# Two recurrences, a gated mixture of experts and a second LSTM on one core: identity made on VectorE, early rows apart, y loads ahead of a store, expert products moved

## The chip, the cores and the metric

One core of a Trainium2 chip runs the whole program. The metric is the time of one execution in device microseconds; the kernel before took 1410.42 us (median of 3, 1409.4 to 1414.86). Engines are called by the profile's names: PE is TensorE (PEld its weight loads), DVE VectorE, ACT ScalarE, POOL GpSimd, SP SyncE. A `q` behind a name (ACTq, SPq) is the queue on which that engine issues transfers.

## The reference

The input x has 8 sequences of 256 tokens with 256 features; cond has 8 rows of 256. Four residual layers follow one another:

```python
x = x + L0(x, cond)     # LSTM over 256 tokens, start state h = cond
x = x + L1(x, cond)     # plain recurrence h = tanh(x W + h U + b), start cond
x = x + L2(x, cond)     # 4 experts and a shared one, each gelu(x W1 + b1) W2 + b2
x = x + L3(x, cond)     # a second LSTM, start cond
# gate of L2: means of x over the whole sequence and its thirds, times gate_w, scaled by
# silu(cond) @ time_w; softmax, the best 2 of 4 experts, one weight per sequence and expert;
# expert 1 skips tokens 85..169, expert 2 skips tokens 0..84
```

The gate needs the mean over all tokens of L1's output, so L3 can't begin before L0 and L1 are through.

## The kernel before

**Passes.** Work is cut in steps of one token (all 8 sequences) and blocks of 32 tokens. Pass 1 runs L0's LSTM for 256 steps and, one step behind, L1's recurrence. Pass 2 runs L3's LSTM for 256 steps. In a step, PE multiplies the state (in two float16 parts of 128 x 8) by 32 weight tiles (`z_half<-h,wh`), DVE adds up (`zs`), ACT takes the tanh of the gates (`cell<-zs`, L956), DVE makes the new cell, ACT its tanh, DVE the new state, and the next step's products can begin. L1's recurrence adds 16 small products on PE (`z_rnn`) to a step of pass 1. `lay_xz` puts the input products of 8 steps into the state's banks with two wide products.

**Fill work.** While PE would wait for the next state it gets wide products of 128x256 in float32 (each of them two records in the trace): first L0's and L1's input products for later blocks (`bulk<-x,wx`; `early_products`), with the transposes of x ahead of them (`up<-ident,x_rows`, `transposes`), then the experts' products (`up<-x,up_w` and `down<-hid,down_w`; `expert_products`). A planner at the head of the function deals them out: `room(u)` says how many products unit u (a step, or one of the stretches between the passes) takes, at most 3 in pass 1 and 4 in pass 2, less what `other_products(u)` says is there already. ACT applies gelu and takes outputs, DVE takes the transposed x into `x1` (`take_xT`, L1269) and half of the input products (`take_fill`, L1277), each in the step that the planner names. SP's queue stores every expert output to DRAM (`store_experts`) and in pass 2 loads it back for the weighted sum (`load_expert`, `load_weighted`).

**Start.** SP loads x of block 0, Wh in halves, Wx and L1's weights. ACT's queue writes a row of one 1 and zeros to DRAM and reads it back with a shifted pitch as the identity matrix, and loads eight small tensors as rows of `rows`. PE turns the rows into columns (`vec`, L749), transposes x, multiplies cond by Wh (`first_h_product`), finds with DVE the largest weight (`max_row`, `max_spread`), from which the scales of the float16 parts come, and then makes block 0's input products (`x_product`, four fills of 4). `WARM_PRODUCTS` products of ones run before any data is there. The first gates (`first_gates`, L949) open step 0.

**Between the passes** (units `DRAIN` to `SECOND`, rooms 2, 4 and 5): the last step of L1's recurrence, the gate's logits (`logits`, 21 small products, of which the last eight need the last two states of the recurrences), expert products, start of L3's banks (`bulk<-first_h,ident`), the gate's chain of 18 small DVE operations up to `spread` (L1562), its broadcast to all partitions on PE, DVE's weighted sum of block 0 (`weigh`, L1589 and L1602) into `x2`, and L3's input products of block 0, first for half k = 0 of the features, then for k = 1. The weighted sum needs expert outputs loaded back from DRAM: SP issues those loads behind the last store of the middle.

**L3's preparation.** In steps 226 to 233 of pass 1 PE makes cond times L3's Wh (`first_h3`, two products of 128x8 in each step), and the planner gives these eight steps no expert products: `other_products` counts the two as 3.

## Time and profile before

| | |
|---|---|
| runs | 1409.4, 1410.42, 1414.86 us; median 1410.42 |
| the profiled execution | 1413.98 us, its span 1412.2 us |
| PE busy, PEld | 1314.3 us (93%), 1161.7 us (82%) |
| DVE, ACT, POOL busy | 1132.9 us (80%), 618.7 us (44%), 0.4 us |
| mean granted TensorE clock | 0.931 |
| chain that ended last, by engine | PE 84%, DVE 10%, ACT 3%, DMA 1% |
| pass 1, first gates to those of its last step | 31.26 to 703.63 us |
| between the passes | 703.63 to 734.14 us |
| pass 2 | 734.14 to 1402.81 us |

The page is read from the outside in: the span in slices shows a start of about 30 us with a busy DMA and a half-speed clock, two long even stretches, a notch between them near 710 us, and a tail in which PE has less to do. A busy share says little here, since PE is given fill work wherever it would wait; what a step costs is read from the distance of one operation that occurs once in it (ACT's `cell<-zs`, twice per step and merged to one row).

### The profile page before, as it was taken

The numbers are of one execution on the slowest core, as the hardware profiler recorded it, in microseconds if no ns is written. First come the engines' busy times: TensorE is split into PE (matmuls) and PEld (weight loads), VectorE is DVE, ScalarE is ACT, GpSimd is POOL, SyncE is SP. The second block draws the span as 40 slices with busy tenths as digits, with TensorE's granted clock in tenths as the row PEclk, the third lists the DMA queues.
The fourth block names the chain that finished last, engine by engine and source line by source line (L and its number), as shares of the span: only waits on it lengthen the run. The fifth ranks groups of instructions, "written<-read, shape, count | busy, mean of one in ns | idle before, by whom it ended". The sixth has DMA issues, their size and how long they took to land.

```text
span 1412.2 us, 60203 instructions
## 1 busy us (share of the span) xinstructions
PE 1314.3 (93%) x23836; PEld 1161.7 (82%) x23836; DVE 1132.9 (80%) x8292; ACT 618.7 (44%) x2734; POOL 0.4 (0%) x5
## 2 busy tenths in 40 slices
PE   7999999999999999999979999999999999986543
PEld 7888888888888988888868888888888888875443
DVE  4898888888888888888948878888787888878775
ACT  2444444444444444443414444444444445443332
POOL 0000000000000000000000000000000000000000
PEclk7999999999999999988989999999999999996555
DMA  3554120010101001100110010010101001010000
GB/s 95 166 179 148 62 100 3 19 48 11 48 10 48 11 10 55 40 3 10 40 60 17 10 62 10 19 46 10 55 10 47 25 19 53 10 54 10 9 3 9
DMA packets 30630, 58.04 MB, mean 41 GB/s; under 512 B 3384, under 2 KB 13452, under 8 KB 29580
## 3 DMA queue, kind: packets, MB, share of 16 engines
q1 hardware_dynamic: 29908, 54.03, 11.2%
q8 instruction: 186, 3.05, 0.9%
q14 instruction: 96, 0.79, 0.2%
q10 hardware_dynamic: 440, 0.17, 0.1%
HBM read 34.73 MB, written 19.46 MB: 38 GB/s over the span
## 4 chain that ended last, share of the span: by engine, by line
PE 84%; DVE 10%; ACT 3%; issue 1%; DMA 1%; ACTq 0%; SPq 0%; DVEq 0%
PE z_half L584 32%; PE down L584 19%; PE up L584 19%; PE bulk L584 7%; PE z_rnn L584 7%; ACT cell L956 2%; DVE zs L1195 2%; DVE h_seq L1219 2%; ACT tanh_c L963 1%; DVE prod L1201 1%; DVE o_scaled L1212 1%; DVE h L1224 1%; DVE cell L1207 1%; DVE h L1220 1%; DMA rows<-in_L_cond_sb_dram 0%
## 5 line engine op out<-in xcount | busy, mean ns | idle before, releaser
L584 PEld LDWEIGHTS z_half<-h,wh 128*128 128x128 f16 x16320 | 480.7, 97 | 158.2 <-DVE h L1224 97.8
L584 PE MATMUL z_half<-h,wh 128*128 128x16 f16 x16320 | 492.9, 170 | 71.0 <-DVE h L1224 69.0
L956 ACT ACTIVATE cell<-zs 128x32 f32<-128x32 f32 x1020 | 217.4, 229 | 567.9 <-DVE zs L1195 567.9
L1195 DVE TENSOR_REDUCE zs<-z_half 128x32 f32<-128x64 f32 x1020 | 215.2, 225 | 158.5 <-PE z_half L584 154.7
L584 PE MATMUL up<-x,up_w 128*128 128x256 f32 x1152 | 311.5, 393 | 0.0
L584 PE MATMUL down<-hid,down_w 128*128 128x256 f32 x1152 | 311.1, 393 | 0.0
L963 ACT ACTIVATE tanh_c<-cell 128x8 f32<-128x8 f32 x1024 | 213.6, 209 | 166.5 <-DVE cell L1207 126.4
L584 PEld LDWEIGHTS up<-x,up_w 128*128 128x128 f32 x1152 | 206.3, 191 | 21.4
L584 PEld LDWEIGHTS down<-hid,down_w 128*128 128x128 f32 x1152 | 205.9, 191 | 21.3
L1201 DVE SCALAR_TENSOR_TENSOR prod<-cell 128x16 f32<-128x16 f32 x1024 | 176.3, 172 | 51.0 <-ACT cell L956 4.0
L1224 DVE TENSOR_TENSOR h<-h_seq,h 128x8 f16<-128x8 f32 x1024 | 170.9, 167 | 9.6 <-DVE h L1220 0.7
L1207 DVE SCALAR_TENSOR_TENSOR cell<-prod 128x8 f32<-128x8 f32 x1024 | 170.6, 167 | 8.8
L1219 DVE TENSOR_TENSOR h_seq<-o_scaled,tanh_c 128x8 f32<-128x8 f32 x1024 | 171.3, 167 | 4.6 <-ACT tanh_c L963 3.0
L1212 DVE TENSOR_SCALAR o_scaled<-cell 128x8 f32<-128x8 f32 x1024 | 169.2, 165 | 0.2
L1220 DVE TENSOR_TENSOR h<-o_scaled,tanh_c 128x8 f16<-128x8 f32 x1024 | 163.5, 160 | 1.0 <-issue 0.7
L991 ACT ACTIVATE hid<-up,vec 128x256 f32<-128x256 f32 x288 | 118.5, 462 | 0.0
L584 PE MATMUL bulk<-x,wx 128*128 128x256 f32 x368 | 108.6, 423 | 6.6 <-DVE x L1602 6.6
L584 PE MATMUL z_rnn<-h,w 128*128 128x16 f16 x2048 | 88.8, 170 | 1.3 <-DVE h L1224 1.3
L584 PE MATMUL z_rnn<-rnn_h,w 128*128 128x16 f16 x2040 | 88.3, 169 | 0.0
L584 PEld LDWEIGHTS bulk<-x,wx 128*128 128x128 f32 x368 | 68.4, 204 | 14.1 <-issue 7.3
L584 PE MATMUL z_half<-xz,ident_z 128*128 128x256 f32 x256 | 72.2, 408 | 2.8 <-DVE zs L1195 1.7
L584 PEld LDWEIGHTS z_rnn<-h,w 128*128 128x128 f16 x2048 | 72.3, 96 | 2.1 <-issue 1.7
(188 smaller groups left out, 721.7 us busy)
## 6 DMA issues: line engine op xcount, KB each, us to landing
expert_out<-y SPq DMA_DIRECT2D x36, 256.0 KB, 2.0
x_products<-y SPq DMA_DIRECT2D x30, 256.0 KB, 2.2
wh<-expert_out SPq DMA_DIRECT2D x28, 256.0 KB, 5.7
xz<-x_products SPq DMA_DIRECT2D x6, 1024.0 KB, 5.0
up_w<-in_L_cond_ew_dram SPq DMA_DIRECT2D x4, 1024.0 KB, 7.7
down_w<-in_L_cond_ew_dram SPq DMA_DIRECT2D x4, 1024.0 KB, 7.9
x_rows<-in_x_dram SPq DMA_DIRECT2D x16, 128.0 KB
wx<-in_L_cond_Wx_dram SPq DMA_DIRECT2D x2, 1024.0 KB, 7.7
```

What stands on the lines that cost most here:

```text
L584: return nc.tensor.matmul(out_ap, lhsT, rhs, start=start, stop=stop, skip_group_check=True)
L956: nc.scalar.activation(cell[:, m, 1:1 + GATES].rearrange("p g b -> p (g b)"), zs[:, m].rearrange("p g b -> p (g b)"), ACT.Tanh, scale=gate ...
L963: nc.scalar.activation(tanh_c[:, m], cell[:, m, 0], ACT.Tanh, scale=0.5).then_inc(cell_tanh, 1)
L991: last = nc.scalar.activation(hid[:, q % 4, j * TOK:(j + 1) * TOK], up_ps[q % 2][:, j * TOK:(j + 1) * TOK], ACT.Gelu_apprx_tanh, bias=bias)
L1195: nc.vector.reduce_sum(zs[:, m], z_of(slot, m).rearrange("p g a b -> p g b a"), AX_X).then_inc(zs_ready, 1)
L1201: nc.vector.scalar_tensor_tensor(prod[:, m], cell[:, m, 2:4], 1.0, cell[:, m, 0:2], ALU.add, ALU.mult).then_inc(prod_ready, 1)
L1207: nc.vector.scalar_tensor_tensor(cell[:, m, 0], prod[:, m, 0], 0.5, prod[:, m, 1], ALU.mult, ALU.add).then_inc(cell_ready, 1)
L1212: nc.vector.tensor_scalar(o_scaled[:, m], cell[:, m, GATES], 1.0, H_SCALE / 2, ALU.add, ALU.mult).then_inc(o_ready, 1)
L1219: nc.vector.tensor_tensor(h_seq[:, slot, m], o_scaled[:, m], tanh_c[:, m], ALU.mult).then_inc(h_parts, 1)
L1220: nc.vector.tensor_tensor(h16[:, m, 0], o_scaled[:, m], tanh_c[:, m], ALU.mult).then_inc(h_parts, 1)
L1224: nc.vector.tensor_tensor(h16[:, m, 1], h_seq[:, slot, m], h16[:, m, 0], ALU.subtract).then_inc(h_ready, 1)
```

## The change

1. **Start.** The identity is made on DVE: 0 to 31 counted up along a row by doubling, transposed in squares of 32, compared with itself, four 32x32 compares on the diagonal. The round trip through DRAM goes. Three small tensors that the start needs are loaded first into `early_rows`, then x of block 0 (now on ACT's queue), then five others into `late_rows`, whose transpose is a second one after `max_spread(0)`. SP begins with Wh. `take_xT` of blocks 0 and 1 moves from DVE to ACT, block 1's transposes move from step 0 to the start, `max_row(1)` and `max_spread(1)` move one fill later, and ACT scales L1's weights before fill 2 instead of after step 0's cell.
2. **Planner.** Rooms of the middle are 5 and 6 in two units instead of 2, 4 and 5; the last step of pass 1 takes 3 products instead of 1; unit 0 of either pass takes none; steps 226 to 233 take up to 2 expert products. All later work moves up with them.
3. **Gate.** The logits are kept in bank `bulk1`, their 13 products from sums are issued before the last step's expert products, and all expert products of the middle stand behind the last logits product.
4. **SP.** The loads of block 0's expert outputs stand ahead of the stores of the middle. They wait only for the last state product of pass 1.
5. **DVE.** The last half block of x1 is finished after the weighted sum; the shared expert's addition is cut in two halves, the second one after half 0's sums begin.

```diff
@@ -54,8 +54,9 @@
 HALF_BLOCK = BLOCK // 2
 ROOM_FIRST = 3
 ROOM_SECOND = 4
-MIDDLE_ROOMS = (2, 4, 5)
-WARM_PRODUCTS = 12
+ROOM_LAST = 3
+MIDDLE_ROOMS = (5, 6)
+WARM_PRODUCTS = 10
...
@@ -127,13 +128,17 @@
     def other_products(u):
         if u < DRAIN:
             slot = u % BLOCK
-            return 2 * (slot % LAID == LAID - 1) + (slot % LAID == RNN_LAG) + 3 * (first_h3_at(u) is not None)
+            return 2 * (slot % LAID == LAID - 1) + (slot % LAID == RNN_LAG) + (first_h3_at(u) is not None)
         slot = (u - SECOND) % BLOCK
         return 2 * (x_products_3_at(slot) is not None) + 2 * (slot % LAID == LAID - 1) + (slot == 1)
 
     def room(u):
         if DRAIN <= u < SECOND:
             return MIDDLE_ROOMS[u - DRAIN]
+        if u == T - 1:
+            return ROOM_LAST
+        if u in (0, SECOND):
+            return 0
         return max((ROOM_FIRST if u < SECOND else ROOM_SECOND) - other_products(u), 0)
...
+
+    EARLY_ROWS = (("L0_b", GATES * HALVES), ("cond", B * HALVES), ("L1_b", HALVES))
+    LATE_ROWS = (("L3_b", GATES * HALVES), ("eb1", E * TILES), ("sb1", TILES), ("eb2", E * HALVES), ("sb2", HALVES))
...
@@ -468,7 +480,6 @@
                     sp.dma_start(x_rows[:, j, :], x[half * j:half * (j + 1), n * BLOCK:(n + 1) * BLOCK, :]
                                  ).then_inc(x_in, 16)
 
-            load_x(0)
             sp.dma_start(wh[:, 0], L0_Wh[0:P]).then_inc(wh_first_in, 16)
...
@@ -535,9 +546,6 @@
                     sp.wait_ge(wh3_split, 1)
                     sp.wait_ge(h0_z, 1)
                     sp.dma_start(wx[:], L3_Wx.rearrange("(k p) n -> p k n", p=P)).then_inc(wx_in, 16)
-            for s in range(DRAIN, SECOND):
-                store_experts(s)
...
@@ -563,6 +571,8 @@
             sp.wait_ge(z_ready, HALVES * z_before(T))
             load_expert(0, E)
             load_weighted(0)
+            for u in range(DRAIN, SECOND):
+                store_experts(u)
             for s in range(T):
                 n, slot = divmod(s, BLOCK)
...
@@ -744,9 +754,10 @@
             for n in range(WARM_PRODUCTS):
                 mm(up_ps[1][:, 0:P], ones[:], ones[:], True, True)
 
-            pe.wait_ge(rows_in, 16 * 8)
-            pe.wait_ge(ident_in, 16)
-            nc.tensor.transpose(up_ps[0][:, 0:NROWS], rows[0:NROWS, :], ident[0:NROWS, 0:NROWS]).then_inc(vec_ps, 1)
+            pe.wait_ge(early_rows_in, 16 * len(EARLY_ROWS))
+            pe.wait_ge(ident_ready, 4)
+            vec_bank = down_ps[:, VEC_AT:VEC_AT + NROWS]
+            nc.tensor.transpose(vec_bank[:, 0:NEARLY], early_rows[0:NEARLY, :], ident[0:NEARLY, 0:NEARLY]).then_inc(vec_ps, 1)
             transposes(0, up_ps[1])
...
+            pe.wait_ge(late_rows_in, 16 * len(LATE_ROWS))
+            late = NROWS - NEARLY
+            nc.tensor.transpose(vec_bank[:, NEARLY:NROWS], late_rows[0:late, :], ident[0:late, 0:late]).then_inc(vec_ps, 1)
             pe.wait_ge(wx_in, 16)
             pe.wait_ge(xT_ready, HALVES)
             for fill in range(FILLS):
                 for r in range(2 * HALVES):
                     x_product(start_banks[fill], fill, r, x1[:, 0:BLOCK], fill_ps, False)
-                if fill == 0:
+                if fill == 1:
+                    pe.wait_ge(vec_ready, 2)
                     max_row(1)
-                if fill == 1:
+                    transposes(1, up_ps[0])
+                if fill == 2:
                     max_spread(1)
             pe.wait_ge(w1_in, 32)
...
+
+            logits = bulk[1][0:B, 0:E]
+
+            def logits_of_sums():
+                pe.wait_ge(span_w_ready, 4)
+                pe.wait_ge(sums_ready, 1)
+                pe.wait_ge(last_sums_ready, 3)
+                mm(logits, ones[0:1, 0:B], gate_b_sb[0:1, :], True, False)
...
@@ -827,6 +857,9 @@
                     max_row(2)
                 if s == L3_STEP + 12:
                     max_spread(2)
+                if s == T - 1:
+                    pe.wait_ge(h0_copied, 1)
+                    logits_of_sums()
                 if s < T:
                     expert_products(s)
                 if lstm and slot % LAID == LAID - 1:
@@ -840,32 +873,18 @@
                             pe.wait_ge(xz_loaded, 32 * n)
                         lay_xz(1 - parity, 0, 0, z_before(s + 1))
 
-
...
             for slot in (BLOCK - 2, BLOCK - 1):
                 for k in range(HALVES):
                     mm(logits, h_seq[:, slot, k], span_w[:, 3, k], False, False)
-            expert_products(T)
             pe.wait_ge(rnn_tanh, T)
...
             last.then_inc(logits_ps, 1)
-            expert_products(T + 1)
-
-            pe.wait_ge(h0_copied, 1)
+            expert_products(DRAIN)
+
+            pe.wait_ge(logits_taken, 1)
             pe.wait_ge(zs_ready, HALVES * z_before(T))
...
             pe.wait_ge(spread_ready, 1)
             mm(z1[:, 2 * P:2 * P + E * B], ones[0:B, :], spread[:].rearrange("p e b -> p (e b)"), True,
                True).then_inc(wb_ps, 1)
-            expert_products(T + 2)
+            expert_products(DRAIN + 1)
...
-            act.wait_ge(seed_ready, 1)
-            act.dma_start(ident_dram, seed[:]).then_inc(seed_out, 16)
-            for name, src in (("L0_b", L0_b.rearrange("(j p) -> j p", p=P)),
-                              ("cond", cond_1024.rearrange("b (j p) -> (b j) p", p=P)),
...
-                act.dma_start(rows[ROWS[name]:ROWS[name] + src.shape[0], :], src).then_inc(rows_in, 16)
-                if name == "L3_b":
-
-                    act.wait_ge(seed_out, 16)
-                    act.dma_start(ident[:], ident_dram.rearrange("p n -> (p n)")[0:P * P].rearrange("(p n) -> p n", p=P)
-                                  ).then_inc(ident_in, 16)
+            def load_row(name, to, at, signal):
+                src = {"L0_b": L0_b.rearrange("(j p) -> j p", p=P),
...
+                act.dma_start(to[at:at + src.shape[0], :], src).then_inc(signal, 16)
+
+            for name, _ in EARLY_ROWS:
+                load_row(name, early_rows, ROWS[name], early_rows_in)
+            for j in range(XTILES):
+                half = B // XTILES
+                act.dma_start(x_rows[:, j, :], x[half * j:half * (j + 1), 0:BLOCK, :]).then_inc(x_in, 16)
+            for name, _ in LATE_ROWS:
+                load_row(name, late_rows, ROWS[name] - NEARLY, late_rows_in)
...
+            def take_xT(n, k, bank):
+                if k == 0:
+                    act.wait_ge(xT_ps, n + 1)
+            take_xT(0, 0, up_ps[1])
+            take_xT(0, 1, up_ps[1])
...
             for j in range(2):
                 take_fill(0, 0, j)
+            for k in range(HALVES):
+                take_xT(1, k, up_ps[0])
+            load_scale(gate_scale, 0)
+            act.wait_ge(scales_ready, 2)
+            for which in range(2):
+                nc.scalar.activation(w1_16[:, 0, which], w1[:, which], ACT.Identity, scale=up_scale[:, 1:2]
+                                     ).then_inc(first_high, 1)
             for j in range(2):
                 take_fill(0, 2, j)
-            load_scale(gate_scale, 0)
             act.wait_ge(dve_fill, dve_filled(0, 3))
             act.wait_ge(act_fill, act_filled(0, 2))
             act.wait_ge(cell_zero, 1)
             first_gates()
             lstm_cell(0)
-            act.wait_ge(scales_ready, 2)
-            for which in range(2):
-                nc.scalar.activation(w1_16[:, 0, which], w1[:, which], ACT.Identity, scale=up_scale[:, 1:2]
-                                     ).then_inc(first_high, 1)
...
-            nc.vector.memset(seed[:, 1:P + 1], 0.0)
-            nc.vector.memset(seed[:, 0:1], 1.0).then_inc(seed_ready, 1)
+
+            side = P // 4
+            nc.vector.memset(ident[:], 0.0).then_inc(ident_zero, 1)
+            nc.vector.memset(count_up[:, 0:1], 0.0).then_inc(counted, 1)
+            width, steps = 1, 1
+            while width < side:
+                dve.wait_ge(counted, steps)
+                nc.vector.tensor_scalar(count_up[:, width:2 * width], count_up[:, 0:width], float(width), None,
+                                        ALU.add).then_inc(counted, 1)
+                width, steps = 2 * width, steps + 1
+            dve.wait_ge(counted, steps)
+            nc.vector.transpose(place_of[:], count_up[:]).then_inc(counted, 1)
+            dve.wait_ge(counted, steps + 1)
+            dve.wait_ge(ident_zero, 1)
+            for q in range(4):
+                square = slice(q * side, (q + 1) * side)
+                nc.vector.tensor_tensor(ident[square, square], count_up[square, :], place_of[square, :],
+                                        ALU.is_equal).then_inc(ident_ready, 1)
             start_lstm()
...
+            take_vec(0, 0, NEARLY)
             dve.wait_ge(wh_first_in, 16)
             nc.vector.tensor_reduce(w_max_of[:, 0:1], wh[:, 0], AX_X, ALU.max, apply_absolute_value=True)
-            dve.wait_ge(vec_ps, 1)
-            nc.vector.tensor_copy(vec[:, 0:NROWS], up_ps[0][:, 0:NROWS]).then_inc(vec_ready, 1)
             dve.wait_ge(wh_in, 16)
...
-            take_xT(0, 0, up_ps[1])
-            take_xT(0, 1, up_ps[1])
+            halve_b(0, "L0_b")
             max_of_row(0)
-            dve.wait_ge(vec_ready, 1)
-            nc.vector.tensor_scalar(half_b[:, 0], columns("L0_b", HALVES * GATES), 0.5, None, ALU.mult)
-            nc.vector.tensor_scalar(half_b[:, 1], columns("L3_b", HALVES * GATES), 0.5, None, ALU.mult
-                                    ).then_inc(half_b_ready, 1)
             find_scales(0, find_power(0))
+            take_vec(1, NEARLY, NROWS)
+            halve_b(1, "L3_b")
...
-                if slot == BLOCK - 1:
+                if lstm and slot == BLOCK - 1 and not last_block:
...
 
-            end_x1(BLOCKS - 1, 1)
             chained = [3]
...
             dve.wait_ge(y_loaded[E], 16)
-            nc.vector.tensor_tensor(first.rearrange(flat), y_back[E].rearrange(flat), x1[:, 0:BLOCK].rearrange(flat),
-                                    ALU.add).then_inc(x2_base, 1)
+            add_shared(0)
             start_lstm()
...
                 weigh(k, 0)
+                if k == 1:
+                    add_shared(1)
...
+            start_x1(BLOCKS - 1, 1)
+            end_x1(BLOCKS - 1, 1)
             for fill in (1, 3):
```

SP's queue at the end of pass 1, `w` and `wh` being the memory into which expert outputs are loaded back. Before:

```order
L487 DMA expert_out<-y 128x512 x2
L537 DMA wx<-in_L_cond_Wx_dram 128x2x1024
L487 DMA expert_out<-y 128x512
L552 DMA w<-expert_out 128x512
L552 DMA wh<-expert_out 128x512 x6
```

and changed:

```order
L498 DMA expert_out<-y 128x512 x3
L548 DMA wx<-in_L_cond_Wx_dram 128x2x1024
L560 DMA w<-expert_out 128x512
L560 DMA wh<-expert_out 128x512 x3
L498 DMA expert_out<-y 128x512
```

The store stood ahead of the four loads of block 0 and now stands behind them.

PE between the passes, from the last step's first products on; `span_w` are the gate's weights, `first_h` L3's start. Before:

```order
L584 MATMUL down<-hid,down_w 128x256
L584 MATMUL z_rnn<-h,w_16 128x16 x8
L584 MATMUL z_rnn<-rnn_h,w_16 128x16 x8
L584 MATMUL z_rnn<-gate_b_sb,ones 8x4
L584 MATMUL z_rnn<-span_w,sums 8x4 x6
L584 MATMUL z_rnn<-span_w,last_sums 8x4 x6
L584 MATMUL z_rnn<-span_w,h_seq 8x4 x4
L584 MATMUL up<-x,up_w 128x256 x2
L584 MATMUL z_rnn<-span_w,rnn_h 8x4 x4
L584 MATMUL up<-x,up_w 128x256 x2
L584 MATMUL down<-hid,down_w 128x256 x2
```

and changed:

```order
L594 MATMUL bulk<-gate_b_sb,ones 8x4
L594 MATMUL bulk<-span_w,sums 8x4 x6
L594 MATMUL bulk<-span_w,last_sums 8x4 x6
L594 MATMUL down<-hid,down_w 128x256 x3
L594 MATMUL z_rnn<-h,w_16 128x16 x8
L594 MATMUL z_rnn<-rnn_h,w_16 128x16 x8
L594 MATMUL bulk<-span_w,h_seq 8x4 x4
L594 MATMUL bulk<-span_w,rnn_h 8x4 x4
L594 MATMUL up<-x,up_w 128x256 x4
L594 MATMUL down<-hid,down_w 128x256
```

No expert product stands between the last recurrence products and the last logits any more.

PE at the start, from the broadcast of the first scale (`z_rnn<-w_all`) to the first state products. Before:

```order
L584 MATMUL z_rnn<-w_all,ones 128x1
L584 MATMUL bulk<-x,wx 128x256 x4
L655 MATMUL down<-ident,w_max 1x128
L584 MATMUL bulk<-x,wx 128x256 x4
L584 MATMUL down<-w_all,ones 128x1
L584 MATMUL z_half<-x,wx 128x256 x8
```

and changed:

```order
L594 MATMUL z_rnn<-w_all,ones 128x1
L773 MATMUL down<-ident,late_rows 128x58
L594 MATMUL bulk<-x,wx 128x256 x8
L665 MATMUL down<-ident,w_max 1x128
L607 MATMUL up<-ident,x_rows 128x128 x4
L594 MATMUL z_half<-x,wx 128x256 x4
L594 MATMUL down<-w_all,ones 128x1
L594 MATMUL z_half<-x,wx 128x256 x4
```

The search for the second scale comes four wide products later on both of its visits to PE, and two transposes stand ahead of the last fills.

## Rows read from the trace of the kernel before

**Rows 1.** The page's first line.

```profile
span 1412.2 us, 60203 instructions
```

**Rows 2.** Timeline of ACT, steps 64 and 224 of pass 1, 1 and 196 of pass 2 (start us, us, operation, idle before).

```profile
203.67 0.43 ACT L956 ACTIVATE cell<-zs 128x32 f32<-128x32 f32 x2 [0.95 <-DVE zs L1195]
...
618.58 0.43 ACT L956 ACTIVATE cell<-zs 128x32 f32<-128x32 f32 x2 [1.32 <-DVE zs L1195]
...
738.03 0.43 ACT L956 ACTIVATE cell<-zs 128x32 f32<-128x32 f32 x2 [2.72 <-DVE zs L1195]
...
1248.72 0.43 ACT L956 ACTIVATE cell<-zs 128x32 f32<-128x32 f32 x2 [1.45 <-DVE zs L1195]
```

**Rows 3.** The chain that ended last, the start (start us, us, what).

```profile
5.84 6.12 DMA rows<-in_L_cond_sb_dram
12.00 0.40 PE up L749
12.40 0.85 PE up L597 x4
...
20.42 3.71 PE bulk L584 x8
```

**Rows 4.** Transfers by issuing line (KB each, median us from issue to landing).

```profile
wh<-in_L_cond_Wh_dram SPq DMA_DIRECT2D x2, 512.0 KB, 6.9
...
w<-in_L_cond_Wh_dram SPq DMA_DIRECT2D x1, 256.0 KB, 9.3
...
ident<-ident_rows ACTq DMA_DIRECT2D x1, 64.0 KB, 7.2
```

**Rows 5.** Windows, the start: busy PE, PEld, DVE, ACT, POOL; granted clock, DMA share, GB/s.

```profile
22.00:23.00 1.00, 1.00 (x3) 0.81 (x3) 1.00 (x2) 1.00 (x3) 0.00 (x0) 0.50 0.00 0
...
25.00:26.00 1.00, 1.00 (x7) 0.85 (x5) 0.98 (x2) 0.01 (x1) 0.00 (x0) 1.00 0.07 16
```

**Rows 6.** Timeline, the first steps of pass 1, and DVE before step 17.

```profile
32.34 1.32 ACT L1062 ACTIVATE w<-w,up_scale 128x512 f16<-128x512 f32 x2
...
40.36 2.91 PE L584 MATMUL bulk<-x,wx 128*128 128x256 f32 x6
...
77.97 0.58 DVE L1269 COPY x<-up 128x256 f32<-128x256 f32 x1
```

**Rows 7.** Windows, step 228 of pass 1 (columns as in rows 5).

```profile
628.00:629.50 1.50, 1.50 (x50) 1.50 (x48) 1.36 (x10) 0.44 (x2) 0.00 (x0) 0.50 0.00 0
```

**Rows 8.** Timeline of ACT, the gates of step 235 of pass 1.

```profile
650.46 0.43 ACT L956 ACTIVATE cell<-zs 128x32 f32<-128x32 f32 x2 [2.72 <-DVE zs L1195]
```

**Rows 9.** Timeline, from the last gates of pass 1 to step 1 of pass 2.

```profile
703.63 0.43 ACT L956 ACTIVATE cell<-zs 128x32 f32<-128x32 f32 x2 [0.59 <-DVE zs L1195]
...
710.10 0.15 DVE L1529 TENSOR_TENSOR gs<-z_rnn,mod 8x4 f32<-8x4 f32 x1 [2.75 <-PE z_rnn L584]
...
712.61 0.24 DVE L1562 SCALAR_TENSOR_TENSOR spread<-gs,ident 8x32 f32<-8x32 f32 x1
...
717.14 0.32 SPq L487 DMA_DIRECT2D expert_out<-y  x1
...
721.07 0.17 DVE L1573 COPY wb<-z_rnn 128x32 f32<-128x32 f32 x1
...
734.14 0.35 ACT L949 ACTIVATE cell<-xz 128x32 f32<-128x32 f32 x2 [0.98 <-ACT xz L1098]
```

**Rows 10.** Windows between the passes (columns as in rows 5).

```profile
708.00:710.00 2.00, 2.00 (x13) 1.14 (x12) 0.00 (x0) 0.00 (x0) 0.00 (x0) 0.50 0.03 8
```

**Rows 11.** The chain that ended last, between the passes.

```profile
714.84 0.33 PE z_rnn L584 x2
...
718.47 3.51 DMA wh<-expert_out
...
724.12 3.75 PE bulk L584 x8
727.87 1.82 PE z_half L584 x8
```

79 lines of the change are left out of this document (45 added, 34 removed).

## Prediction

> **What bounds the kernel.** I read the slices of the page first, then ACT's timeline for the length of a step, then the chain of waits in the three places that aren't even. A step of pass 1 takes 2.593 us (414.91 us over 160 steps) and one of pass 2 takes 2.619 us (510.69 over 195) [rows 2], with three or four wide products in most of them. These even stretches hold nearly all of the span [rows 1]. The sequence of state product, sum, gates, cell and state sets their pace; moving a wide product from one such step to another changes nothing as long as PE's work fits. So the change is worth what it does in the start, in the steps whose clock fell, and between the passes.
>
> In the **start** the chain waits 6.12 us for the last of the small rows, which land at 11.96 us, and only then can PE turn them and transpose x (0.40 and 0.85 us) [rows 3]. From there to the first gates PE is never idle, but its clock is still at half (0.50) at 22 us and full only at 25, after narrow products first and wide ones later [rows 5]; the first eight records of wide products take 3.71 us [rows 3].
>
> **Between the passes** (30.51 us from the last gates to the first ones of pass 2 [rows 9]) the logits are read at 710.10, the gate's chain ends at 712.85, SP issues a store at 717.14 and the loads behind it, the last load that half 0 needs lands at 721.98, and L3's input products begin at 724.12 [rows 9, 11]. The clock is at half from 708 on [rows 10], and the first eight records of those products take 3.75 us where the next eight take 1.82 [rows 11].
>
> **The change, part by part.**
>
> *Identity and early rows.* On DVE about a dozen small operations replace the round trip; none depends on a load. The trace has no such transpose. Its bounds are 0.15 us (a small DVE operation) and 0.58 (a copy of 128x256) [rows 6, 9]; near 0.2 each, the identity is there at some 4 us, before any x, and costs nothing. That cover would go only if x landed at 4 us. What PE then needs is x, now fourth and fifth on ACT's queue: ten issues up to the one at 5.84 [rows 3] make about 0.53 us each, so the second half of x is issued near 2.9 us. Small transfers on this queue took 6.12 and 7.2 us to land [rows 3, 4]; I take 6.7, since they met the same load, so x lands at 9.6. The transposes end at 10.45 instead of 13.25: **2.8 us gained**. Bounds: Wh's second half, issued near 1.2 and landing 6.9 us later [rows 4], lets the narrow products start at 8.1 at best (gain 5.1); with the 9.3 us of L1's weights [rows 4] x lands at 12.2 (gain 0.2). Two warm-up products fewer lie in the wait for x and cost nothing.
>
> *What is added on the start's path.* The second transpose of rows costs at most the first one's 0.40 [rows 3]. The second scale now comes four wide products later: today PE has made eight of the sixteen wide products of the fills when it is through with this search, now twelve, and ACT scales L1's weights (1.32 [rows 6]) behind it and ahead of fill 2. So the first gates, for which fill 2 is needed, come some 1.5 us later: 1.32 and the switch around it. Part returns in step 0, since the four transposes (0.85 at half clock [rows 3], half of that at full) and ACT's scaling leave it; I let 0.6 return and count 0.9 lost. With the rows this path costs **1.3**; bounds 0.4 (only the rows) and 1.9 (nothing returns). The start gives 1.5.
>
> *Early steps.* Six records in step 3 took 2.91 us at half clock [rows 6]; at full clock the same number takes 1.37 (three quarters of 1.82 [rows 11]). Now wide products are there from step 1 on, the lull of narrow products ahead is shorter, and I expect the clock to hold: 1.5 gained. Against it, DVE takes a transposed x (0.58 [rows 6]) and a fill in one step nine times instead of seven; at 0.3 each, 0.6 lost (bounds 0 and 1.2). Net **0.9**.
>
> *Steps 226 to 233.* From step 224 to 235, 31.88 us pass [rows 2, 8] where eleven even steps take 28.52. The clock was at half there, at a PE busy for 1.50 of 1.50 us with narrow products [rows 7]; the wide products that follow then ran at half speed. With two wide products in most of these steps the columns are back. Some of the 3.36 us is DVE's own search for the largest weight: 0.4. So **2.9** gained; bounds 0 (the clock falls all the same) and 3.4. The Trainium skill, page "TensorE: Matmul & The Clock Gate", section "Why this matters for your kernels", has it that a PE kept busy without long gaps keeps its full clock. By that rule the wide products would be worth nothing here and the sum 2.9 less; the trace disagrees, with full busy time at 0.50.
>
> *Between the passes.* The logits lose what stands ahead of them: two expert products at half clock (1.9, half of 3.75 [rows 11]) and 13 small products (0.7), so they are read at about 707.5. The three expert products of the last step (1.4 at full clock) end just as the last state is ready, and delay L1's last step by 0.3 at most. The gate's chain takes 2.75 as now, to 710.25. PE meanwhile makes five expert products, 2.3 at full clock (ten records of 0.228, from 1.82 for eight), and L3's start, 1.3, then the broadcast, 0.33 [rows 11]: 711.4. The four loads wait only for the last state product, are issued from 703.7 on, and land by 708.9, at 3.5 us behind the last issue [rows 11]: no wait any more. From DVE's copy at 721.07 to the first input product at 724.12 are 3.05 us [rows 9, 11], 0.2 of it a load; so L3's products can begin at 714.2, 9.9 earlier. PE's six expert products end at 714.1, so they don't delay them. If the clock is full, those products save another 1.9 (3.75 less 1.82). **11.8** gained. Ahead of today's fall stand all of L1's last products and the logits with one wide product in some 4 us (703.6 to 707.6); in the changed order three wide products cut this, and at most 1.5 us without any are left. At half clock the five products take 4.7 and L3's start 0.6 more: 2.9 less, gain 8.9. The store goes behind the loads, and nobody waits for it soon.
>
> *Step 0 of pass 2.* It takes 3.89 us from gates to gates [rows 2, 9], since four wide products stand before the state product. Without them it takes about an even step plus lay_xz's overlap, 2.7: **1.2** gained; bounds 0.9 and 1.3. The tail has six fewer steps with expert products; their cover was the recurrence, so 0, give or take 0.6.
>
> **Sum**: 1.5 + 0.9 + 2.9 + 11.8 + 1.2 = 18.3. Against the profiled execution's 1413.98 us this gives 1395.7. That execution lies 3.56 above the median of 1410.42, so I forecast **1392.1 us**.
>
> **Rivals.** *A, half clock in the middle*: as worked out, 2.9 less, 1395.0. For it: the clock did fall there. Against: the shorter lull. *B, thin steps keep the half clock elsewhere*: step 3 and steps 226 to 233 give nothing (1.5 and 2.9), 1396.5. *C, x lands with Wh*: the narrow products start at 8.1, 2.3 more than I count, 1389.8. A rule of the Trainium skill, page "DMA: Bandwidth & Descriptors", section "Queues, rings and completion order", says that transfer engines take turns between the rings of different issuing engines, so that x on ACT's ring would not stand behind Wh. The small rows' 6 to 7 us behind SP's large loads [rows 3, 4] speak against much of it. *D, the loads don't come early*, because something other than the store holds them: the 11.8 is gone, 1403.9. Against it: SP's order has nothing else between. *E, slower*: every spot with few wide products (the steps with x's transposes, step 0 of pass 2, the new middle) drops the clock, and it stays at half for two or three steps. A half-clock step with three wide products takes about 1.5 longer (2.91 less 1.37, as in step 3); nine such spots with two steps each cost 27, and with the 18.3 that makes 1419. It decides from 17 such steps on. Against it: seven spots of this kind exist today and the average step of pass 1 is even.
>
> **Chances.** Forecast 0.50, A 0.20, B 0.10, C 0.10, D 0.07, E 0.03. A measurement tells about 0.5% from no change, 7.05 us. D (6.5) is within it, E above, the rest are faster: 0.90, 0.07 and 0.03. The range takes in A, B, both together (1399.4) and C with some scatter of the runs: 1387 to 1400.
>
> **What would show it.** Right: first gates of pass 1 near 30.4 us and step 0 about 0.6 shorter; identity before 5 us; clock 1.0 in steps 226 to 233 and 11 steps in about 29; loads issued within 1 us of the last state product; logits read about 3.9 us after the last gates of pass 1 (now 6.5); about 19 us between last and first gates instead of 30.5; a first step of pass 2 below 3 us. Wrong: a wait of DVE for a load in the weighted sum, x landing after 12 us, or steps of 4 us at half clock in other places than now.

## The result and the profile after

The changed kernel takes **1400.77 us** (median; 1399.93 to 1401.21), the kernel before 1412.27 beside it: a ratio of 0.9918, 95% interval 0.9895 to 0.9942. That is 11.5 us less. The profiled executions differ by 13.2 us (1413.98 and 1400.77). The forecast had 18.3. Runs in which the chip was in its slower state (one of the kernel before, 1498.29 us, and one of the kernel with w1's scaling moved, 1704.09 us) are left out of every comparison below.

The page's first line, after:

```profile
span 1398.9 us, 60210 instructions
```

ACT's timeline, after (start us, us, operation): step 64, step 224 and step 235 of pass 1, its last step, the first two steps of pass 2, its step 196 and its last one.

```profile
201.99 0.43 ACT L975 ACTIVATE cell<-zs 128x32 f32<-128x32 f32 x2 [0.59 <-DVE zs L1227]
...
616.62 0.43 ACT L975 ACTIVATE cell<-zs 128x32 f32<-128x32 f32 x2 [0.81 <-DVE zs L1227]
...
645.30 0.43 ACT L975 ACTIVATE cell<-zs 128x32 f32<-128x32 f32 x2 [0.61 <-DVE zs L1227]
...
698.81 0.43 ACT L975 ACTIVATE cell<-zs 128x32 f32<-128x32 f32 x2 [1.31 <-DVE zs L1227]
...
717.01 0.35 ACT L968 ACTIVATE cell<-xz 128x32 f32<-128x32 f32 x2 [0.98 <-ACT xz L1130]
...
719.51 0.43 ACT L975 ACTIVATE cell<-zs 128x32 f32<-128x32 f32 x2 [1.33 <-DVE zs L1227]
...
1231.62 0.43 ACT L975 ACTIVATE cell<-zs 128x32 f32<-128x32 f32 x2 [1.45 <-DVE zs L1227]
...
1389.51 0.44 ACT L975 ACTIVATE cell<-zs 128x32 f32<-128x32 f32 x2 [1.36 <-DVE zs L1227]
```

Against the same steps before [rows 2, 8, 9], these rows give the change's account. "Lead" is by how much the changed kernel is earlier.

| stretch | lead gained, forecast | lead gained, measured |
|---|---|---|
| start, to step 1 (35.14 to 37.05) | 1.5 | -1.9 |
| steps 1 to 224 | 0.9 | 3.9 |
| steps 224 to 235 | 2.9 | 3.2 |
| steps 235 to the last | 0 | -0.3 |
| last gates to first gates of pass 2 | 11.8 | 12.3 |
| step 0 of pass 2 | 1.2 | 1.4 |
| pass 2 from step 1 on | 0 | -5.2 |
| sum | 18.3 | 13.3 |

The even middle of pass 1 is unchanged (414.63 us over the 160 steps from 64 on, 414.91 before); that of pass 2 is 1.4 us longer (512.11 from step 1 to 196, 510.69 before). Three stretches differ from the forecast: the start, the early steps and pass 2. The experiments are about the first and the last of them, and about the stretch between the passes, which gave most of the gain. None is about the early steps.

**The start.** TensorE's timeline, after:

```profile
5.55 0.30 PE L760 MATMUL down<-ident,early_rows 26*128 26x26 f32 x1
12.79 1.12 PE L607 MATMUL up<-ident,x_rows 128*128 128x128 f32 x4 [6.93 <-DMA x_rows<-in_x_dram]
```

Four windows of the start, after (columns as in rows 5):

```profile
6.00:8.00 2.00, 0.00 (x0) 0.00 (x0) 1.97 (x3) 0.96 (x2) 0.00 (x0) 1.00 1.00 388
...
10.00:12.00 2.00, 0.00 (x0) 0.00 (x0) 0.00 (x0) 0.00 (x0) 0.00 (x0) 0.50 0.28 96
...
11.00:12.00 1.00, 0.00 (x0) 0.00 (x0) 0.00 (x0) 0.00 (x0) 0.00 (x0) 0.50 0.27 91
...
25.00:26.00 1.00, 1.00 (x4) 0.81 (x3) 0.07 (x1) 0.84 (x2) 0.00 (x0) 0.50 0.06 16
```

The early rows are turned at 5.55 us, the rows before only at 12.00 [rows 3], so the identity and the rows no longer hold anything. But TensorE then waits 6.93 us for x. The transfer engines are full at first (a share of 1.00 from 6 to 8 us), and from 10 us on busy for only 0.28 of their time, with x still under way. The transposes begin at 12.79, no earlier than before (12.40 [rows 3]), and the clock is still at half at 25 us, where it was full before [rows 5].

**Between the passes.** The chain that ended last, after (start us, us, what):

```profile
702.33 0.35 PE bulk L594 x8
702.67 1.93 PE up L594 x8
...
705.83 0.33 PE z_rnn L594 x2
706.16 1.49 PE down L594 x6
707.65 1.29 PE up L594 x6
708.95 1.88 PE bulk L594 x8
```

SP's timeline, after, the loads of pass 2's first block:

```profile
698.74 0.32 SPq L560 DMA_DIRECT2D w<-expert_out  x1
699.11 2.50 SPq L560 DMA_DIRECT2D wh<-expert_out  x3
```

No DMA stands in this chain any more. L3's first eight records take 1.88 us instead of 3.75 [rows 11]; TensorE goes from the logits to them without a pause. They start 10.14 us after the last gates; the forecast had 10.6.

### The profile page after: what moved, and what is told of

Same layout as the page of the kernel before. It is cut to its first block, busy times and chain, and to the rows that moved or that the text cites. A ratio compares the mean times of both kernels' runs of the same rounds, so it can differ in the third digit from the quotient of the medians.

```text
span 1398.9 us, 60210 instructions
## 1 busy us (share of the span) xinstructions
PE 1306.0 (93%) x23833; PEld 1154.0 (82%) x23833; DVE 1133.7 (81%) x8300; ACT 620.5 (44%) x2738; POOL 0.4 (0%) x5
## 3 DMA queue, kind: packets, MB, share of 16 engines
q8 instruction: 186, 3.05, 0.9%
## 4 chain that ended last, share of the span: by engine, by line
PE 83%; DVE 9%; ACT 3%; issue 1%; DVEq 0%
PE z_half L594 32%; PE down L594 19%; PE up L594 19%; PE z_rnn L594 7%; PE bulk L594 6%; DVE zs L1227 1%; DVE h_seq L1251 1%; ACT cell L975 1%; ACT tanh_c L982 1%; DVE prod L1233 1%; DVE o_scaled L1244 1%; DVE h L1256 1%; DVE cell L1239 1%; DVE h L1252 1%; PE bulk L921 0%
## 5 line engine op out<-in xcount | busy, mean ns | idle before, releaser
L594 PEld LDWEIGHTS down<-hid,down_w 128*128 128x128 f32 x1152 | 205.2, 190 | 20.9
```

Source lines behind the costliest of these rows:

```text
L594: return nc.tensor.matmul(out_ap, lhsT, rhs, start=start, stop=stop, skip_group_check=True)
```

## Experiments

All times of steps below are those of the same ACT operation as above.

### x by another queue, in another form

The first kernel issues x third on SP's queue:

```diff
             sp.dma_start(wh[:, 1], L0_Wh[P:D]).then_inc(wh_in, 16)
+            load_x(0)
...
-            for j in range(XTILES):
-                half = B // XTILES
-                act.dma_start(x_rows[:, j, :], x[half * j:half * (j + 1), 0:BLOCK, :]).then_inc(x_in, 16)
```

> The changed kernel, with one edit: the two loads of the first block's x are issued on SP's queue right behind the two halves of Wh, instead of on ACT's queue behind the early rows. In the changed kernel PE waits 6.9 us for them, until 12.79 us, though they are issued at 2.07 to 3.36. Theory Q (they land late because they share ACT's queue, or stand behind its rows): on SP they land by 7 to 9 us, first gates at about 29 to 30 us instead of 33.7, the time near 1397. Theory F (they are slow by their own form, two transfers of four sequences each, or by the half clock of TensorE behind them, whatever queue issues them): they land at 12 to 13 us again, first gates at 33 to 34, the time as the changed kernel's, 1400 to 1402.

The second keeps ACT's queue and changes the form:

```diff
-            for j in range(XTILES):
-                half = B // XTILES
-                act.dma_start(x_rows[:, j, :], x[half * j:half * (j + 1), 0:BLOCK, :]).then_inc(x_in, 16)
+            for b in range(B):
+                at = b % (B // XTILES) * BLOCK
+                act.dma_start(x_rows[at:at + BLOCK, b // (B // XTILES), :], x[b, 0:BLOCK, :]).then_inc(x_first_in, 16)
```

> The changed kernel, with the first block's x loaded by eight transfers of one sequence each (32 partitions each), on ACT's queue as in the changed kernel, counted on a semaphore of their own. Theory F (the form of the two transfers keeps them slow: few of the 16 DMA engines carry each): the last of the eight lands at 8 to 10 us though its issue ends some 4 us later than now, first gates at 30 to 31 us, the time 1397 to 1399. Theory Q (the place in ACT's queue): eight issues there take about 5 us instead of 1.3, so x lands later than 12.8, at 13 to 16 us, first gates at 34 to 37, the time 1401 to 1404.

The third puts `load_x(0)` ahead of both halves of Wh on SP's queue.

> The changed kernel, with the first block's x issued on SP's queue ahead of the two halves of Wh, where the kernel before has it. Theory Q (a transfer lands in the order of its queue, about 2 us later for each one ahead): x lands at 6 to 9 us, the transposes are over before 10, Wh comes 1 to 1.5 us later than now, first gates at 28.5 to 30, the time 1395 to 1397. Theory W (Wh, now behind x, holds the narrow products or DVE's search, so x's lead is lost): first gates at 31 or later, as with x in the third place or worse.

x third on SP's queue, TensorE's timeline:

```profile
10.88 1.12 PE L608 MATMUL up<-ident,x_rows 128*128 128x128 f32 x4 [4.93 <-DMA x_rows<-in_x_dram]
```

x ahead of Wh, TensorE's timeline:

```profile
7.48 0.66 PE L608 MATMUL up<-ident,x_rows 128*128 128x128 f32 x4 [1.16 <-DMA x_rows<-in_x_dram]
10.15 3.55 PE L595 MATMUL bulk<-vec,wh 128*128 128x8 f32 x16 [2.02 <-DMA wh<-in_L_cond_Wh_dram]
```

| x of the first block | transposes start | first gates | time, us |
|---|---|---|---|
| fourth and fifth on ACT's queue (the change) | 12.79 | 33.69 | 1400.77 |
| eight transfers on ACT's queue | 11.70 | 32.45 | 1398.72 |
| two, third on SP's queue | 10.88 | 30.98 | 1396.40 |
| two, ahead of Wh on SP's queue | 7.48 | 29.98 | 1394.82 |

How much of this is scatter? Eight profiled kernels begin the start in the same way, the changed one among them; their transposes begin between 12.76 and 13.70 us. The five of them in which nothing differs up to the first gates have these between 33.27 and 34.28. So differences under 1 us between single profiles of the start can't be read.

The queue and the place on it are the larger cause, but not the only one: eight transfers, which take ACT's queue until 6.1 us instead of 3.4, still land 1.1 us earlier, ahead of all eight. So form counts as well, though x did not land by 10 us as that theory had it. The transfer packets of the changed kernel's trace show where the time goes. x's 256 packets of 1 KB move from 6.51 to 12.15 us, although x was issued from 2.07 to 3.36. The first one moves after Wh's second half has landed (5.95). Until 10.97 packets of SP's queue move beside them. From 11 to 12 us they are alone, and on average 4.3 are under way at a time. The Trainium skill, page "DMA: Bandwidth & Descriptors", section "Why a DMA increments its semaphore by 16 and not by 1", says that a transfer is divided over the largest number of engines, at most 16, that divides the outermost dimension of both sides. x's is 4 sequences in DRAM and 128 partitions on the chip, so by that page 4 of 16 engines carry it, an estimated share of 0.25. The trace agrees: 0.27 from 11 to 12 us. No run here shows the engines one by one. Ahead of Wh x comes at 7.48, and then Wh is what TensorE waits for, until 10.15.

### ACT's scaling of w1 behind the first cell again

The two activations on `w1_16` go back from ahead of fill 2 to behind `lstm_cell(0)`.

> The changed kernel, with ACT's scaling of the second layer's weight rows put back behind the first cell, where the kernel before has it. If ACT's 1.3 us ahead of the first fills are on the path, as the forecast had it (0.9): first gates 0.9 to 1.3 us earlier (32.4 to 32.8), step 0 longer by 0.5 (3.9 instead of 3.4), net 0.4 to 0.8 us. If x landing late hides it: first gates at 33.5 to 33.8 as now, and step 0 longer, net 0.5 us slower.

Measured: first gates at 32.64, step 0 3.88 us, 0.53 earlier at step 1, 1399.12 us (median of three). The rows tell why. After, DVE's fill 3 and the gates:

```profile
32.27 0.88 DVE L1309 TENSOR_SCALAR xz<-z_half,vec 128x256 f32<-128x256 f32 x2 [0.75 <-PE z_half L594]
...
33.69 0.35 ACT L968 ACTIVATE cell<-xz 128x32 f32<-128x32 f32 x2
```

With the edit:

```profile
31.73 0.88 DVE L1309 TENSOR_SCALAR xz<-z_half,vec 128x256 f32<-128x256 f32 x2 [0.75 <-PE z_half L594]
...
32.64 0.35 ACT L968 ACTIVATE cell<-xz 128x32 f32<-128x32 f32 x2 [2.31 <-DVE xz L1309]
```

From the end of DVE's fill to the gates 0.54 us pass in the changed kernel and 0.03 with the edit. So ACT is late by 0.5 us, and step 0 gives those 0.52 back. The other 0.54 of the earlier gates is fill 3 itself coming earlier: TensorE's clock rose within 25 to 26 us instead of within 26 to 27. The kernel in which only SP's empty order differs (below) has the same shift, with its gates at 33.27, so the edit need not be its cause, and 0.53 at step 1 is within the scatter of the start. Together with x third on SP's queue:

> The changed kernel, with the first block's x on SP's queue behind Wh and with ACT's scaling of w1 back behind the first cell. The single edits gave first gates 2.7 and 1.05 us earlier than 33.7, the second with 0.52 of it given back in step 0. Added up: first gates at 29.9 to 30.1 and the second cell at 33.8 to 34.0, so 3.1 to 3.3 us less at the second cell, and a time of 1396 to 1397.5. If the two share a cover (x lands earlier, so that another wait ends the same stretch), only 2.7.

Second cell at 34.69 where x alone gave 34.34; 1396.04 us against 1396.40. No gain of the edit can be told from scatter: the forecast's 0.9 us for it was about 0.

### The loads ahead of the stores, alone

On the kernel before:

```diff
-            for s in range(DRAIN, SECOND):
-                store_experts(s)
...
             load_weighted(0)
+            for u in range(DRAIN, SECOND):
+                store_experts(u)
```

> The kernel before, with one edit: SP issues the loads of the second pass's first block right behind the last state product, and the stores of expert outputs of the units between the passes behind them. Nothing else of the change. In the kernel before the loads are issued behind a store at 717.14 us and the last one lands at 721.98. Theory S (the loads' wait for that store is what holds L3's products, as a part of the forecast's 11.8 us): DVE's weighted sum runs as soon as the gate's chain ends at 712.85, L3's products start at about 717 instead of 724, the time 6 to 7 us less, near 1405 to 1408 beside 1412 to 1414 for the kernel before. Theory P (TensorE's own queue of products in the middle holds them, so that the loads are hidden anyway): nothing or under 1 us.

It takes **1403.01 us**, ratio 0.9921 (0.9905 to 0.9938): moving these two lines alone gives as much as the whole change, as far as the two intervals tell. Last gates to first gates: 702.14 to 722.96, so 20.8 us instead of 30.5. The chain that ended last there:

```profile
712.15 0.20 DVE wb L1572
...
714.82 1.97 PE bulk L583 x8
```

SP's timeline of the same kernel:

```profile
702.07 0.32 SPq L549 DMA_DIRECT2D w<-expert_out  x1
702.44 1.37 SPq L549 DMA_DIRECT2D wh<-expert_out  x3
...
714.08 0.32 SPq L487 DMA_DIRECT2D expert_out<-y  x1
```

I had expected 6 to 7 us, with L3's products starting at 717; they start at 714.82, and the first eight records take 1.97 us instead of 3.75 [rows 11]. DVE's copy of the gate's weights comes at 712.15 instead of 721.07 [rows 9]. In the kernel before it stood behind an addition that waits for a load; DVE's timeline there:

```profile
720.43 0.69 DVE L1569 TENSOR_TENSOR x<-w,x 128x512 f32<-128x512 f32 x1 [7.59 <-DMA w<-expert_out]
```

The wait had a second price. The prediction read the clock there as at half from 708 us on. Two later windows of the kernel before (columns as in rows 5) show it back at full while TensorE still works, and at half again after TensorE has stood idle for the loads:

```profile
716.00:718.00 2.00, 1.53 (x8) 1.00 (x6) 0.00 (x0) 1.57 (x4) 0.00 (x0) 1.00 0.02 7
...
722.00:724.00 2.00, 0.00 (x0) 0.00 (x0) 1.89 (x6) 0.00 (x0) 0.00 (x0) 0.50 0.04 15
```

So the 3.75 us of the first eight records followed from that wait too, and SP's order alone takes them down to 1.97. What it leaves of the change's gain here, 2.6 us, is mostly the logits: they are read 5.91 us after the last gates in this kernel, 3.97 in the changed one.

In the changed kernel itself the same two lines were then put back:

> The changed kernel, with only SP's order put back: the stores of the units between the passes ahead of the loads. In the changed kernel the planner has no expert output due in these units (the next store is issued at 723.9), so this order should move nothing there. Theory N (the move of SP's order is empty in the changed kernel; the planner's new plan took the store out of the way): the time and the middle as in the changed kernel, 18.2 us from last to first gates, within 0.3. Theory S (the order itself gives the gain): 3 us or more slower.

18.21 us between the gates, 1399.54 us: nothing. The new plan has no store due there, so the loads are as early with either order. SP's next two rows in the changed kernel:

```profile
723.93 0.32 SPq L498 DMA_DIRECT2D expert_out<-y  x1
724.35 1.34 SPq L560 DMA_DIRECT2D wh<-expert_out  x3
```

The gain is the loads' freedom from that store, and the change brings it about in two ways at once.

### The cover of wide products

First the three expert products of pass 1's last step are taken away (`ROOM_LAST = 0`):

> The changed kernel, with no expert products in the last step of the first pass instead of three (the planner puts them elsewhere; the last ones come one step later). Theory C (the three wide products ahead of the logits keep TensorE's clock at full through the middle): without them the clock falls at about 702 to 705, the two stages of eight and six products run at half, and the middle takes 2 to 3 us more than 18.2; the time 1402 to 1404. Theory L (they only delay the last state products): the middle becomes 0.3 to 1 us shorter, the clock stays at 1.00, the time 1400 or a little less.

19.13 us between the gates instead of 18.20. The two windows of this kernel around its logits:

```profile
700.00:702.00 2.00, 1.27 (x33) 1.14 (x33) 0.67 (x6) 1.00 (x4) 0.00 (x0) 0.83 0.82 242
702.00:704.00 2.00, 2.00 (x5) 1.64 (x6) 1.74 (x15) 0.20 (x1) 0.00 (x0) 0.50 0.61 231
```

The clock falls, as theory C said, though it is back near 705, so that the price is 0.9 us and not 2 to 3. The time (1399.68) is no worse: in pass 2, whose expert products now end a step later, step 199 takes 2.90 us instead of 3.23 and step 215 2.62 instead of 4.43. Then the room in the search for the largest weight is put back (`3 * (first_h3_at(u) is not None)`):

> The changed kernel, with the room in steps 226 to 233 of the first pass as before (three places kept free for each product of the search for the largest weight, so no expert product there). If the changed room is what gave the 3.2 us between steps 224 and 235: those eleven steps take 31.8 us again instead of 28.7, with the clock at half in them, and all of it stays lost at the first gates of the second pass. In the tail the expert products end at step 200 instead of 196, which gives back up to 1 us if their early end costs something there. The time 1402.5 to 1404. If the clock holds anyway, no change in these steps.

ACT's timeline of that kernel, steps 231 and 232:

```profile
635.19 0.44 ACT L975 ACTIVATE cell<-zs 128x32 f32<-128x32 f32 x2 [1.25 <-DVE zs L1227]
639.22 0.44 ACT L975 ACTIVATE cell<-zs 128x32 f32<-128x32 f32 x2 [2.75 <-DVE zs L1227]
```

Its window over step 231:

```profile
635.00:639.00 4.00, 4.00 (x61) 3.45 (x59) 2.35 (x19) 0.96 (x5) 0.00 (x0) 0.50 0.00 0
```

Steps 231 and 234 take 4.03 and 4.05 us instead of 2.60 and 2.61, and from step 224 to 235 31.65 us pass instead of 28.68: 3.0 us lost, the forecast's mechanism with its size. In pass 2 this kernel gains 2.7 us on the changed one, 0.6 at step 199 (2.62) and 1.8 at step 215, of which more below; the time is 1401.37 us.

### The tail: clock or instructions

In pass 2 the changed kernel loses 5.2 us, 1.4 of them ahead of step 196 and 3.8 behind it. Two extra wide products per step after the last expert product, whose results nobody reads:

```diff
+                if s > LAST_EXPERT and s < T - 1:
+                    for n_warm in range(max(2 - 2 * (x_products_3_at(slot) is not None and not last_block)
+                                            - 2 * (slot % LAID == LAID - 1), 0)):
+                        mm(tb(up_ps[1][:, 0:TOK]), ones[:], x1[:, 0:BLOCK, 0, :], True, True)
```

> The changed kernel, with up to two extra wide products of TensorE in each step of the second pass after its last expert product (step 196 on), less where the step has x products or lays z out; nobody reads what they write, the output is the same. In the changed kernel those products end six steps earlier than before, the granted clock falls at about 1238 us instead of 1267, and the second pass loses 5.2 us of its 18.5 us lead after step 44. Theory T (the loss is TensorE's clock with nothing wide to do): step 215 back from 4.43 to about 2.6, the steps that lay z out back from 3.2 to 2.6, the end 4 to 6 us earlier, the time 1395 to 1397. Theory I (the loss is DVE's instruction supply, whose holes of 0.33 us fall on another place of the step): only step 215 and the layout steps move, 2 to 3 us, and steps 224, 232, 240 and 248 stay at 2.87. Theory W (extra wide products delay the narrow ones of the cell): the steps grow by 0.1 or more each, the end 3 us later or worse.

The mean granted clock rose from 0.940 to 0.975, yet pass 2 took only 2.0 us less. Steps 207, 239 and 247 became 2.56 and 2.5 (from 3.2) and step 215 3.21 (from 4.43), but nine others grew by 0.2; steps 224, 232 and 240 stayed at 2.88. Step 215 varies by itself, as shown below; against the kernel with SP's empty order, where it takes 2.62, the extra products gain only 0.4 us in pass 2 (668.37 to 668.00). Theory T has a part; for the rest theory I is left. So DVE's instructions were shifted:

```diff
+            for n_shift in range(12):
+                nc.vector.memset(shift[:, n_shift:n_shift + 1], 0.0)
```

> The changed kernel, with twelve writes of 60 ns added on DVE behind the identity (to a tile that nobody reads), where DVE waits some 8 us for x. In the second pass some steps of the changed kernel are 0.2 to 0.4 us longer than the same steps of the kernel before (2.87 instead of 2.59 or 2.52 at steps 224, 232 and 240), with a hole of 0.33 us on DVE that no semaphore explains. Theory I (DVE's instruction supply: a hole comes at a fixed place of its instruction stream, and costs what the step leaves no room for there): a shift of twelve instructions moves the holes to another place of the step, the steps 224, 232 and 240 change to 2.5 to 2.7 or other steps around them become long, and the first pass shows other long steps too. Theory T (these steps are long by their own work in the changed kernel's order): they stay at 2.87 to 2.90.

> As the run with twelve writes, but with forty (2.4 us, still over before x lands). Theory I: once more another set of long steps, different from both the changed kernel and the shift of twelve; the sum over both passes differs by up to 2 us. Theory T: the same steps at 2.87 to 2.90 as in the changed kernel.

The twelve writes take 0.19 us together, not 0.7, in a wait of DVE (2.26 us, for the turned rows). The times are **1394.71** and 1395.76 us (one run each). DVE's timeline in the changed kernel, inside step 224 of pass 2 (the number in brackets is the idle time before; "issue" means that the profile shows nothing it waited for):

```profile
1309.05 0.17 DVE L1256 TENSOR_TENSOR h<-h_seq,h 128x8 f16<-128x8 f32 x1
1309.55 0.17 DVE L1251 TENSOR_TENSOR h_seq<-o_scaled,tanh_c 128x8 f32<-128x8 f32 x1 [0.34 <-issue]
```

In the same kernel the step's own length is the distance of these two rows of ACT's timeline, 2.87 us:

```profile
1307.86 0.44 ACT L975 ACTIVATE cell<-zs 128x32 f32<-128x32 f32 x2 [2.13 <-DVE zs L1227]
...
1310.73 0.44 ACT L975 ACTIVATE cell<-zs 128x32 f32<-128x32 f32 x2 [1.70 <-DVE zs L1227]
```

Shifted by twelve, it is 2.59:

```profile
1302.96 0.44 ACT L976 ACTIVATE cell<-zs 128x32 f32<-128x32 f32 x2 [2.13 <-DVE zs L1228]
...
1305.55 0.44 ACT L976 ACTIVATE cell<-zs 128x32 f32<-128x32 f32 x2 [1.42 <-DVE zs L1228]
```

Step 232 goes from 2.87 to 2.52 with either shift, and some thirty other steps of pass 2 change by 0.1 to 0.4, two thirds of them downwards. In pass 1 the long steps move too (step 6 with the shift of twelve, step 5 with that of forty). But I had expected another set of long steps with forty than with twelve, and steps 224 to 248 are the same in both; 17 other steps of pass 2 differ between the two.

The traces say why. Number DVE's records in order from 0. The holes of steps 224, 232 and 240 in the changed kernel stand ahead of records 8895, 9023 and 9151, 128 apart. Now take every record of DVE after 40 us that waits for no semaphore and yet starts over 0.12 us after the one before has ended: there are 1 to 20 in each of the seventeen traces, and the number of every one leaves 63 when divided by 128. So the holes keep their place in the stream while the instructions move past them. Shifted by twelve, record 8895 is one of step 224's first sums, which stand behind a wait for TensorE anyway.

Two rivals fall with this. The edit also adds a tile of 160 bytes per partition and so moves other tiles, but their place can't tie holes to record numbers. And it isn't the time at which the passes start: with x ahead of Wh, the twelve writes take pass 2 from step 1 on from 668.85 to 665.48 us, and the time from 1394.82 to 1392.22 (4 and 5 runs; the second kernel is the last one below). Theory I holds. In the DMA part of the page stand the loads of instructions:

```profile
q14 instruction: 96, 0.79, 0.2%
```

These are packets of 8 KB. After 40 us there are 95 in the changed kernel, and 72 of them start while DVE is at records 50 to 75 of a stretch of 128. After the three holes named one starts 0.7 us later each time (1310.23, 1331.49, 1352.73). So the hole comes where DVE passes from one such piece of its instructions to the next; that passing on is what takes the time is argued from this place.

Is any shift good, or was the kernel before well placed?

> The kernel before, with twelve small writes on DVE right behind the seed of the identity, where DVE waits for Wh; nothing else. Theory G (the kernel before happens to sit well: its holes in DVE's instruction stream fall where DVE waits anyway, and the change moved them): the steps 224 to 248 of the second pass, 2.52 to 2.59 now, or others around them become longer by 0.2 to 0.35, and the time is 1 to 4 us more. Theory M (the shift is worth the same anywhere): 3 to 4 us less, 1408 to 1411. Theory Z: within 1 us, since what it gains in some steps it loses in others.

1413.09 us, ratio 0.999 (0.9978 to 1.0001; ten runs): theory Z by the time, though theory G's steps did grow. On its way pass 1 gains 1.5 us up to the last gates, and pass 2 loses 1.0 from step 1 on and 1.5 in its last 60 steps, with step 232 at 2.72 instead of 2.52. So the kernel before sat well in pass 2 and not so well in pass 1, and the change moved DVE's stream to where pass 2 pays 3 us.

A second part is **step 215**. It takes 4.43 us in the changed kernel, since x's products and those that lay z out meet at half clock; the chain of waits there:

```profile
1282.47 1.91 PE bulk L594 x4
1284.38 2.33 PE z_half L594 x28
```

In nine of the thirteen other kernels made from the change it takes 2.61 or 2.62, in four 2.96 to 4.44. The window 1280 to 1285 us of the changed kernel, then of the one with SP's empty order:

```profile
1280.00:1285.00 5.00, 5.00 (x42) 3.90 (x42) 4.14 (x28) 1.53 (x8) 0.00 (x0) 0.50 0.01 3
```

```profile
1280.00:1285.00 5.00, 4.45 (x77) 3.82 (x76) 4.44 (x30) 1.70 (x8) 0.00 (x0) 1.00 0.00 0
```

The two programs differ in nothing that acts; measured from the start of step 215, the clock rose some 7 us later in one. Which of the two happens is decided by shifts of tenths of a microsecond that I can't trace further.

### The edits together

> The changed kernel with three edits at once: the first block's x on SP's queue ahead of Wh, ACT's scaling of w1 behind the first cell, and twelve small writes on DVE behind the identity. Alone they gave, at the first gates of the second pass, 4.0, 0.6 and 1.2 us, and the shift another 3 us from there to the end. If they add up: second cell 4.5 to 5 us earlier than the changed kernel's 37.05, the end 8 to 10 us earlier, the time 1390 to 1392.5. If the shift's gain hangs on where the instructions meet the rest of the kernel and not on DVE's stream alone (ACT's order changes too), it may be gone: 1394 to 1396.

1392.45 us, ratio 0.9851 (0.9832 to 0.987), as expected; but the second cell comes at 33.98, later than the 33.34 of x ahead of Wh alone. ACT's edit was suspected and dropped:

> The three joined edits without the one on ACT: the changed kernel with the first block's x on SP's queue ahead of Wh and twelve small writes on DVE behind the identity; w1 is scaled ahead of fill 2, as in the changed kernel. The trace of the joined kernel shows the second cell at 33.98 us, of x alone ahead of Wh at 33.34, so ACT's edit seems to gain nothing once x is early and to cost 0.5 in step 0. If so: second cell at 33.3 to 33.5, the end 0.5 to 0.7 us earlier than in the joined kernel, the time 1391.3 to 1392.2. If ACT's edit was worth its 0.5 to 1 us here as well: 1393 or more.

Second cell at 33.20, **1392.22 us**, ratio 0.9844 (0.9829 to 0.9859). In the profile this is 1.1 us less than the joined kernel; the medians differ by 0.2, which can't be told apart. It is the fastest kernel of the study: 8.5 us below the change, 22 below the kernel before.

## Why the prediction was too low

It said 1392.1 us; 1400.77 were measured, 8.7 more and just above its range. The direction and the place of the gain were right. Two steps of the working failed, the landing of x in the start and the tail put at 0; the early steps, which came out 3.0 us better than forecast, in part by luck, hid some of that. And the point that it started from was low. Step by step:

- **Identity and early rows** (right in mechanism, wrong in size). "I take 6.7, since they met the same load, so x lands at 9.6": it landed near 12.8, 3.2 us later, and with it went the whole gain of the start. The price was taken from small rows and an identity of 64 KB, though x has 128 KB a half and a form of its own; the bound of 9.3 us from L1's weights [rows 4] was the nearer one, and gives x at 12.2. From x to the first gates 20.9 us passed; the forecast had 20.8.
- **ACT's scaling**: counted as 0.9 lost, worth about 0. It delays the gates by 0.5 us, a third of the 1.5 that I took, since fill 3 on DVE ends only 0.5 us ahead of them, and step 0 returned all of it.
- **Early steps** (too small, 0.9 against 3.9). Steps 3 and 4 gave 2.0 by the clock, as the forecast had step 3 (1.5). The collisions cost nothing net. And step 42, 3.88 us before and 2.59 after, had been overlooked: it is the same half clock behind x's transposes. In the kernel with SP's order alone this step takes 2.86 with the same products, so a part of that gain is chance. No run tests these steps.
- **Steps 226 to 233**: 2.9 forecast, 3.2 measured, and 3.0 lost again by putting the room back. The rule of the Trainium skill cited there, that a busy TensorE keeps its clock, has no support here: TensorE was busy all the time at 0.50 before [rows 7], and in the window of the thin kernel above as well.
- **Between the passes**: 11.8 forecast, 12.3 measured; logits read 3.97 us after the last gates (3.9 forecast), clock full throughout. Rival A (half clock) and D (no early loads) didn't come. What the forecast didn't see is that the plan frees the loads even without SP's order, and that SP's order alone would have given 9.7 of it. It also counted 1.9 for a clock that was at half "from 708 on"; the clock had recovered by 716 and fell again in the loads' wait, so this saving belongs to the loads.
- **Tail** ("its cover was the recurrence, so 0, give or take 0.6"): **-5.2, the largest miss**. It is made of three terms: 3.05 from DVE's instruction stream (668.37 us from step 1 to the last gates with SP's empty order, 665.32 with the shift of twelve), a term that the forecast did not have, 1.6 from step 215 (670.00 in the changed kernel, 668.37), and 0.5 left. Of the 5.2, 1.4 lie ahead of step 196, so the first term is not the tail's alone. The last fits step 199, which lays z out: 3.22 us instead of 2.61, since the expert products that kept the clock now end at 196. With their end at step 200 it takes 2.62.
- **The reference point.** The forecast took off 3.56 us, because the profiled execution lay that much above the median of three runs. Beside the experiments the kernel before had medians of 1413.85 to 1414.43 with 6 to 13 runs: the profiled 1413.98 was typical and the median of three low. This is 3.6 of the 8.7 us; the other 5.1 are the terms above.

Rival C (x with Wh) was refuted: with x on ACT's own queue it comes almost 7 us after Wh's second half (6.0 us). The Trainium skill's rule of turns between rings, cited there, would have moved some of x beside Wh; the trace does not agree, with x's first packet at 6.51 us. Beside the later loads of SP's queue (Wx and L1's weights) x did move. Rival E (clock falls in many new spots) didn't come either.

## What to carry over

A wait that a store puts ahead of loads at a stage's border is worth looking for first: moving two lines gave here as much as the rebuilt start and the new plan together. Price a transfer by rows of its own size and form, not by its neighbours on the queue. Where two engines go hand in hand in every step, compare variants at the same instruction phase, or try a shift by a dozen cheap instructions, before a difference of 0.3% is put down to the change; and take more than three runs for the point that a forecast starts from.
